# Decoder round trip split in two, mask rows copied by VectorE, batch 1's rope on VectorE, weight loads in three passes

## The diff under test

The decoder's store and its turned loads become two calls, in stages 1 and 3 instead of both in stage 4. The mask rows of the third slot are copied by VectorE instead of by two DMA transfers of ScalarE's queue. Batch 1's cosine, split and both sines run on VectorE (the first two were GpSimd's). MATS is loaded by the sync queue at the start, and W12, W12N and VDEC in stages 1, 2 and 3 at tick 8 instead of all at the start of stage 1. Some operations change their places in TensorE's and ScalarE's order: decode, the turn of the first half's maxima (tick 11 instead of 10), v and out products, modulation, and the products of the tail. The diff, cut:

```diff
@@ -253,6 +252,7 @@
             sp.dma_start(X[:, 2 * L:], xT[:, 2 * L:]).then_inc(in_x, 16)
+            sp.dma_start(MATS[:, :], mats).then_inc(in_mats, 16)
 
@@ -271,10 +271,8 @@
                 sp.wait_ge(scratch[b % 2], 64 * (b // 2 + 1))
-                if s < 2:
-                    sp.wait_ge(rows_set, 2 * (s + 1))
-                else:
-                    sp.wait_ge(third_set, 32)
+                if b < SLOTS:
+                    sp.wait_ge(rows_set, 2 * (b + 1))
                 if b >= SLOTS:
@@ -297,10 +295,13 @@
 
-            def turn_decoded():
+            def store_decoded():
 
...
                 sp.dma_start(SCRU, UDEC[:, :]).then_inc(dec_scratch, 16)
+
+            def turn_decoded():
+
                 sp.wait_ge(dec_scratch, 16)
@@ -316,7 +317,9 @@
                     store_parts(s + 3)
-                if s == B - 4:
+                if s == 1:
+                    store_decoded()
+                if s == 3:
                     turn_decoded()
@@ -488,20 +491,20 @@
             y_product(1)
-            decode(0)
             v_product(0)
             qk_product(1)
+            decode(0)
             y_product(2)
             v_product(1)
+            qk_product(2)
             decode(1)
-            qk_product(2)
-            decode(2)
             scores_for_max(0, 0)
...
             scores_for_max(0, 4)
+            decode(2)
             scores_for_max(0, 5)
@@ -518,8 +521,8 @@
                         qk_product(s + 3)
-                    if tick == 6 and tail:
-                        turn_heads(s - 1)
+                    if tick == 11:
+                        turn_max(s + 1, 0)
                     scores_for_max(s + 1, tick)
@@ -531,12 +534,12 @@
                         turn_out(s - 1)
-                    if tick == 6 and front:
+                    if tick == 6 and tail:
+                        turn_heads(s - 1)
+                    if tick == 8 and tail:
+                        out_product(s - 1)
+                    if tick == 8 and front:
                         v_product(s + 3)
-                    if tick == 9 and tail:
-                        out_product(s - 1)
-                    if tick == 10:
-                        turn_max(s + 1, 0)
                     scores(s, tick)
@@ -589,60 +592,60 @@
             pv(B - 2, 1, 1)
+            turn_max(B - 1, 1)
             scores(B - 1, 0)
+            scores(B - 1, 1)
             decode_weights()
-            turn_max(B - 1, 1)
-            scores(B - 1, 1)
-            turn_out(B - 2)
             scores(B - 1, 2)
             scores(B - 1, 3)
+            turn_out(B - 2)
             scores(B - 1, 4)
+            scores(B - 1, 5)
             o2_product(0)
-            scores(B - 1, 5)
+            turn_heads(B - 2)
             scores(B - 1, 6)
-            turn_heads(B - 2)
             scores(B - 1, 7)
...
             out_product(B - 2)
+            scores(B - 1, 9)
             o2_product(1)
-            scores(B - 1, 9)
             scores(B - 1, 10)
+            scores(B - 1, 11)
             h_product(0, 0)
-            scores(B - 1, 11)
             pv(B - 1, 0, 0)
...
             h_product(0, 1)
+            turn_out(B - 1)
+            f_product(0, 0)
             h_product(0, 2)
-            turn_out(B - 1)
+            f_product(0, 1)
             h_product(0, 3)
-            f_product(0, 0)
             turn_heads(B - 1)
...
             h_product(1, 1)
-            f_product(0, 1)
             out_product(B - 1)
...
             f_product(0, 2)
+            o2_product(3)
             f_product(0, 3)
-            o2_product(3)
+            h_product(2, 1)
+            h_product(2, 2)
             f_product(1, 0)
-            h_product(2, 1)
             f_product(1, 1)
+            h_product(2, 3)
             f_product(1, 2)
-            h_product(2, 2)
-            h_product(2, 3)
             f_product(1, 3)
+            f_product(2, 0)
             h_product(3, 0)
             h_product(3, 1)
+            f_product(2, 1)
             h_product(3, 2)
-            f_product(2, 0)
             h_product(3, 3)
-            f_product(2, 1)
             f_product(2, 2)
@@ -650,16 +653,13 @@
         def _(act):
-            def copy_rows():
-                act.wait_ge(rows_set, 2)
-                act.dma_start(QS[2][MROW + 2:, :, :], QS[0][MROW + 2:, :, :]).then_inc(third_set, 16)
-                act.dma_start(KS[2][MROW:, :, :], KS[0][MROW:, :, :]).then_inc(third_set, 16)
-
-            def load_ffn():
-                act.dma_start(MATS[:, :], mats).then_inc(in_mats, 16)
-                act.dma_start(VDEC[:, :], vdec).then_inc(in_vdec, 16)
-                act.dma_start(W12[:, :, :], w12).then_inc(in_ffn, 16)
-                act.dma_start(W12N[:, :, :], w12n).then_inc(in_ffn, 16)
+            def load_ffn(n):
+                if n == 0:
+                    act.dma_start(W12[:, :, :], w12).then_inc(in_ffn, 16)
+                if n == 1:
+                    act.dma_start(W12N[:, :, :], w12n).then_inc(in_ffn, 16)
+                if n == 2:
+                    act.dma_start(VDEC[:, :], vdec).then_inc(in_vdec, 16)
 
@@ -774,49 +774,48 @@
             take_qk(0)
-            copy_rows()
             demodulate(1)
+            modulate(2)
             part1(0)
-            modulate(2)
             take_qk(1)
+            demodulate(2)
+            modulate(3)
             take_v(0)
+            part1(1)
             take_decoded(0)
-            demodulate(2)
             take_v(1)
-            part1(1)
             take_decoded(1)
             take_qk(2)
+            take_v(2)
             take_decoded(2)
-            take_v(2)
             take_max(0, 0)
...
             part1(2)
-            modulate(3)
             for s in range(B - 1):
...
                 for tick in range(12):
+                    if tick == 0 and s + 4 < B:
+                        modulate(s + 4)
+                    if tick == 0 and s == 5:
+                        signs()
                     if tick == 0 and s == 6:
                         mean_magnitudes()
-                    if tick == 0 and s == 1:
-                        load_ffn()
                     if tick == 0:
...
                         demodulate(s + 3)
-                    if tick == 3 and s == 5:
-                        signs()
                     if tick == 4 and front:
...
                         take_heads(s - 1)
-                    if tick == 7 and front:
+                    if tick == 8 and 0 < s < 4:
+                        load_ffn(s - 1)
+                    if tick == 9 and front:
                         take_v(s + 3)
-                    if tick == 7 and s + 4 < B:
-                        modulate(s + 4)
-                    if tick == 10:
+                    if tick == 11:
                         take_max(s + 1, 0)
@@ -833,8 +832,8 @@
             take_out(B - 2)
+            exponent(B - 1, 1)
             take_max(B - 1, 1)
-            exponent(B - 1, 1)
             exponent(B - 1, 2)
@@ -849,9 +848,9 @@
             hidden(0, 1)
+            take_heads(B - 1)
             hidden(0, 2)
             hidden(0, 3)
-            take_heads(B - 1)
             hidden(1, 0)
@@ -873,7 +872,7 @@
             def cosine(b):
-                if b == 1:
+                if b == 2:
                     pool.wait_ge(in_rope, 16)
@@ -907,8 +906,6 @@
 
-            cosine(1)
-            split(1)
             cosine(2)
@@ -945,12 +942,11 @@
 
-            def set_rows(i):
-                if i == 0:
+            def set_rows(i, side):
+                if i == 0 and side == 0:
                     dve.wait_ge(in_rows, 16)
-
-                for S, R in ((QS, ROWSQ), (KS, ROWSK)):
-                    v.tensor_copy(S[i][:, :, :], R.unsqueeze(1).to_broadcast([P, H, L])).then_inc(rows_set, 1)
+                S, R = ((QS, ROWSQ), (KS, ROWSK))[side]
+                v.tensor_copy(S[i][:, :, :], R.unsqueeze(1).to_broadcast([P, H, L])).then_inc(rows_set, 1)
 
@@ -958,9 +954,11 @@
 
-            def cosine_first():
-                dve.wait_ge(in_rope, 16)
-                dve.wait_ge(qk_sb, 2)
+            def cosine(b):
+                if b == 0:
+                    dve.wait_ge(in_rope, 16)
+                dve.wait_ge(qk_sb, 2 * b + 2)
+                wait(dve, rope_ready, b)
                 v.tensor_tensor(RC[:, :, :], QK[:, :, :], ROPE[:, 0, :].unsqueeze(1).to_broadcast([P, 2, L]),
@@ -1018,14 +1016,15 @@
 
-            def split_first():
-                dve.wait_ge(part1_made, 1)
-                v.tensor_tensor(REST[:, :, :], RP[:, 0, :, :], PARTS[:, 0, 0, :, :], ALU.subtract) \
+            def split(b):
+                dve.wait_ge(part1_made, b + 1)
+                wait(dve, part_made, 3 * b)
+                v.tensor_tensor(REST[:, :, :], RP[:, b, :, :], PARTS[:, b, 0, :, :], ALU.subtract) \
                     .then_inc(part_made, 1)
-                dve.wait_ge(part_made, 1)
```

(26 more changed lines are left out.)

## What the kernel has to compute

```python
y   = clip(einsum(x * styles, weight) * dcoefs + bias, -256, 256)
q, k, v = heads(y @ Wq.T + bq), heads(y @ Wk.T + bk), heads(y @ Wv.T + bv)
q, k = rope(q), rope(k)
att = softmax(where(tril, q @ k.T / sqrt(8), -inf))
x   = x + (att @ v) @ Wo.T + bo
U   = (cond @ W_dec + b_dec).reshape(B, 129, 30)
p   = U @ V                                   # per batch: 128 x 128 weight and a bias row
o   = x @ p[:, :128] + p[:, 128]
h   = gelu(o @ binarize(w1).T + b1)
out = x + h @ binarize(w2).T + b2
```

## Baseline

| what | value |
|---|---|
| median of three runs | 174.82 us (174.2 to 175.29) |
| profiled execution, own time | 174.84 us |
| profiled execution, span of the core | 173.0 us |
| PE busy | 146.1 us, 84% of the span |
| DVE busy | 110.1 us, 64% |
| ACT busy | 102.9 us, 59% |
| POOL busy | 59.6 us, 34% |
| mean granted TensorE clock | 0.961 |
| moved by DMA | 17.71 MB, mean 102 GB/s |

### Profiler output for the unedited kernel

How to read it: one execution, slowest core, us unless ns; L and a number is a source line. 1 busy time by engine, 2 the same in 40 slices (tenths; PEclk the granted TensorE clock), 3 DMA queues, 4 the chain that set the end, 5 groups by cost and what they waited for, 6 DMA issues and landing times.

```text
span 173.0 us, 4167 instructions
## 1 busy us (share of the span) xinstructions
PE 146.1 (84%) x1587; PEld 106.7 (62%) x1590; DVE 110.1 (64%) x216; ACT 102.9 (59%) x213; POOL 59.6 (34%) x60
## 2 busy tenths in 40 slices
PE   1579807859979879999989998399999999999992
PEld 1336306448859748958959957378879766454471
DVE  0376765965939876966957958374964582627352
ACT  3243540077939847958949939368946686644600
POOL 7000399242971970773872872400000000000000
PEclk9999996987999999999999999969998799999999
DMA  4999748633858383813632834370000000000303
GB/s 93 236 356 204 177 130 176 146 72 97 179 143 269 112 156 101 166 46 89 148 100 72 164 72 102 85 136 3 6 2 5 3 4 0 0 0 3 118 10 115
DMA packets 14802, 17.71 MB, mean 102 GB/s; under 512 B 2166, under 2 KB 12006, under 8 KB 14612
## 3 DMA queue, kind: packets, MB, share of 16 engines
q1 hardware_dynamic: 14086, 14.82, 34.6%
q10 hardware_dynamic: 696, 2.62, 5.9%
HBM read 10.64 MB, written 5.37 MB: 93 GB/s over the span
## 4 chain that ended last, share of the span: by engine, by line
PE 36%; POOL 22%; issue 12%; DMA 11%; DVE 5%; ACT 5%; SPq 5%; ACTq 1%; POOLq 0%; DVEq 0%
PE PSM L582 6%; POOL RS L887 6%; PE PST L564 4%; POOL REST L901 4%; POOL PARTS L907 4%; PE POUT L440 3%; DMA QS<-NM 3%; DVE MX L989 3%; POOL RC L880 3%; POOL RP L895 3%; PE PIN L551 3%; ACT PARTS L696 3%; DMA parts<-PARTS 2%; POOL PARTS L904 2%; PE PSM L387 2%
## 5 line engine op out<-in xcount | busy, mean ns | idle before, releaser
L989 DVE TENSOR_REDUCE MX<-PSM 128x2 f32<-128x512 f32 (+1 forms) x96 | 61.4, 684 | 25.5 <-PE PSM L387 24.9
L711 ACT ACTIVATE PX<-PST 128x512 f32<-128x512 f32 x96 | 52.1, 593 | 9.9 <-PE PST L418 8.2
L387 PE MATMUL PSM<-KS,QS 128*128 128x128 bf16 x256 | 35.8, 229 | 7.0 <-DMA KS<-parts 6.7
L387 PEld LDWEIGHTS PSM<-KS,QS 128*128 128x128 bf16 x256 | 22.2, 102 | 10.4 <-DMA KS<-parts 8.1
L417 PE MATMUL PST<-QS,KS 128*128 128x128 bf16 x128 | 22.6, 229 | 4.8 <-DMA QS<-NM 4.8
L385 PE MATMUL PSM<-KS,QS 65*128 65x128 bf16 x128 | 22.7, 231 | 0.4 <-DVE MX L989 0.4
L418 PE MATMUL PST<-QS,KS 65*128 65x128 bf16 x128 | 22.6, 229 | 0.0
L440 PE MATMUL POUT<-PX,VA 128*32 128x256 f32 x256 | 20.1, 386 | 2.3 <-ACT PX L711 2.3
L880 POOL TENSOR_TENSOR RC<-QK,ROPE 128x512 f32<-128x512 f32 x7 | 9.4, 1336 | 32.7 <-ACT QK L689 32.7
L417 PEld LDWEIGHTS PST<-QS,KS 128*128 128x128 bf16 x128 | 12.9, 103 | 6.9 <-DMA QS<-NM 5.3
L737 ACT ACTIVATE NM<-PIN 16x256 bf16<-16x256 bf16 x16 | 5.8, 365 | 17.2 <-PE PIN L400 17.1
(11 more groups left out here) (109 smaller groups left out, 242.2 us busy)
## 6 DMA issues: line engine op xcount, KB each, us to landing
parts<-PARTS SPq DMA_DIRECT2D x32, 128.0 KB, 2.2
KS<-parts SPq DMA_DIRECT2D x16, 128.0 KB, 3.7
QS<-parts SPq DMA_DIRECT2D x16, 128.0 KB, 3.8
QS<-parts SPq DMA_DIRECT2D x16, 64.0 KB, 3.5
KS<-parts SPq DMA_DIRECT2D x16, 64.0 KB, 3.7
PX<-wdec SPq DMA_DIRECT2D x1, 967.5 KB, 8.0
X<-xT SPq DMA_DIRECT2D x1, 768.0 KB, 10.9
outT<-PX SPq DMA_DIRECT2D x3, 256.0 KB, 2.4
```

Of the source, the lines that this page charges most:

```text
L387: m = mm(out[:, at:at + P], QS[s][:, h, q], KS[s][:, h, q], start=True, stop=True)
L711: nc.scalar.activation(PX[:, 6 * (b % 2) + u // 2, 512 * (u % 2):512 * (u % 2) + 512], PST[(12 * b + u) % 3][:, :], ACT.Exp, scale=float(D ...
L989: v.tensor_reduce(MX[:, b % 2, t, h0:h0 + nh], PSM[(12 * b + n) % 3][:, :].rearrange("p (h k) -> p h k", h=nh), AX.X, ALU.max) \
```

## A guess before measuring

TensorE is nearly always busy in the attention stages, so only its stops and slower clock yield time: 174.8 - 4.4 (decoder) - 2.9 (front) + 0.8 (loads, later maxima) = 168.3 us, range 165.5 to 172.0.

## Measured

The changed kernel takes 166.32 us (median of four, 164.64 to 168.32) against 175.06 us (174.2 to 176.14) for the kernel before. The profiled execution is the fastest of the four: it took 164.64 us with a span of 162.8 us, 10.2 us shorter than before, where the medians differ by 8.7 us.

A forecast was written before the change was run, and what follows sets the result against it.

The forecast's parts named there:

- the weight loads: Stages 1 and 2: two loads that landed in 5.3 us and more, issued while stacks load; part of 0.8 us lost.
- the tail: End of the kernel: its reordered operations were counted as nothing.
- The decoder: Stage 4: moving the store two stages ahead takes the sync queue's wait off the chain; 4.4 us gained.
- 2.7 us of wait: Stage 4: about 3.3 us of store and load issues on the chain; only 0.7 us remains, in stage 3.
- 1.7 us of slow clock: From 111 to 120 us: TensorE's mean granted clock of 0.81 over 9 us, counted as 1.7 us gained.
- The front: Before the attention stages: faster store of batch 0's parts and earlier start of batch 1's stack; 2.9 us gained.
- the store of the first parts: Front: without the mask rows' DMA, batch 0's store drops from 4.13 us towards the median 2.2 us; 1.9 us gained.
- batch 1's rope: Front: on VectorE it starts batch 1's stack earlier; perhaps 1 us gained where batch 1 is waited for.
- the later turn of the maxima: Attention stages: it uses up slack; part of 0.8 us lost, at worst 0.7 us in each of six stages.

## Afterwards

### Why the prediction was right in direction and too small

A gain of 6.5 us was forecast (168.3 us, range 165.5 to 172.0); the medians differ by 8.7 us and the profiles by 10.2 us. The main cause is the wait that the sync queue held in front of a row of maxima. Before, that queue stored the decoded weights, waited 2.60 us for the landing and issued the turned loads, and only then the maxima for which TensorE stood still: a stop of 3.52 us, and behind it the granted clock at 0.50 (1.2 instead of 2.4 GHz) in the window from 113 to 115 us. From the profile before, TensorE's wait (us in all, times, longest) and that window (length; PE, PEld, DVE, ACT, POOL busy; clock, DMA, GB/s):

```profile
PE PST L417 <- DMA QS<-NM: 3.5, 1, 3.5
...
113.00:115.00 2.00, 2.00 (x14) 1.23 (x14) 1.24 (x4) 0.74 (x2) 0.00 (x0) 0.50 0.89 141
```

Stage 5 fell from 15.75 to 10.84 us. With the store and the turn put back in one place alone the kernel took 171.88 us (171.01 to 172.71) against 166.32 us (164.64 to 168.32), and its stages 4 and 5 were 5.27 us longer. The Trainium skill, page "TensorE: Matmul & The Clock Gate", section "Part 1: The HAM clock gate", has the array idle at half rate and released by activity. The traces agree in part: the half clock is there behind the stop and gone where the stop is gone, but while TensorE stood still, from 108 to 110 us, the granted clock still read 1.00; it read 0.50 only after work had resumed at 111.1 us.

Two steps of the prediction failed: the weight loads, priced as a loss where they were a gain (2.2 us off), and the tail, counted as nothing where it gained 1.6 us. Point by point:

- **The decoder, forecast 4.4 us (2.7 us of wait, 1.7 us of slow clock).** Measured 4.27 us net. Stage 5 gained 4.91 us: TensorE's idle time there fell by 3.58 us and its busy time by 1.33 us, the clock's part. Stage 4 gave back 0.64 us, because the turned loads still stand ahead of a row of maxima there: their two issues took 1.91 us and TensorE waited 0.95 us. So the wait was worth 2.9 us and the clock 1.3 us. The mechanism was right, and the two terms' errors cancel. What stage 4 loses follows those two issues: in the five kernels that turn there they took 0.94, 0.95, 1.74, 1.91 and 2.26 us, and the stage 11.50, 11.51, 11.98, 12.14 and 12.50 us; in the two that turn later it took 11.49 and 11.50 us. Stage 5 took 10.84 to 11.46 us in those five, so the changed kernel's profile is the best of them and the gain there is 4.3 to 4.9 us.
- **The front, forecast 2.9 us (1.9 us for the store of the first parts, 1 us for batch 1's rope).** Measured 2.9 us between the two profiles, and 1.9 to 2.9 us by the five kernels that share the changed front, up to the end of stage 0. That the sum came out is partly luck. The mechanism of the first term, 1.29 MB of copies that slow the store, was right and bigger than forecast: the store took 2.33 us less and started 1.57 us earlier, mostly because its issues on the sync queue were shorter (two pairs of 0.91 and 1.09 us instead of 1.98 and 2.66 us). Of these 3.90 us the stack's loads took back 0.35 us and the stretch behind the first score 0.64 us. With the copies put back alone the front was 4.7 us longer; 2.2 us of that came by another path, since they also delayed the load of X, which the new order needs earlier. Before, that order wasn't there, so less of it showed. The forecast's 1 us for batch 1's rope can't be told from the spread of the fronts (with the cosine and split back on GpSimd the front was 0.3 to 1.3 us longer). The Trainium skill, page "DMA: Bandwidth & Descriptors", section "Issuing engines are not separate DMA queues", says that transfers started by different engines run on the same 16 DMA engines and interleave; the trace agrees, as copies on ScalarE's queue stretched the sync queue's store from 1.80 to 3.59 us.
- **The weight loads and the later turn of the maxima, forecast 0.8 us lost.** This is the first step that failed, by its sign. Stage 1 gained 1.43 us and stages 2 and 3 stayed within 0.01 us of 25.48. The forecast priced the loads where they went and not where they had been: as one burst they already held up a row of maxima (wait 0.6 us) and a stack (1.2 us) in stage 1. With the burst put back alone both waits returned (1.3 and 1.0 us) and stage 1 took 14.76 us against 12.73 us. The later turn was not put back alone; no stage of the attention got longer by more than 0.03 us except stage 4, whose loss is told above.
- **The tail, forecast nothing.** This is the second step: a change of order was put at nothing without a row to say so, and the tail gained 1.6 us. Two kernels with the old order at the full clock took 11.59 and 11.60 us where five with the new order took 11.16 or 11.17 us, so the order is worth 0.43 us. The other 1.17 us are a fall of the granted clock to 0.50 from 133 to 136 us in the profile of before. It returned neither with the old order alone nor with the old order and the stop together (one profile each), although the same 18 products of the decoder's weights stand ahead of that place, and TensorE is busy around them, both in the profile with the fall and in the one with the stop and the old order, without it. What brought it stays open; it may belong to that one execution.

The sum by measured terms is 4.27 + 2.92 + 1.43 + 1.58 = 10.2 us of the span, where 6.5 us were forecast: the missing 3.7 us are the loads (2.2 us) and the tail (1.6 us), less a little on the decoder. It compares one profile of each kernel, and the one after is the fastest of four executions; between the medians the gain is 8.7 us. Not put back alone, and so not priced, are the order of TensorE's and ScalarE's work inside the stages and in the front, and the earlier load of MATS (the identity and the output projection's weights).

### What to carry to other kernels

Price a wait in a queue that issues in order by what stands behind it, not by what it moves (here 121 KB, and 5.27 us): split such a round trip so that the wait finds its transfer landed, and don't put the second half ahead of an urgent transfer either. When a burst of loads is spread out, first price what the burst holds up where it is. Count a DMA copy inside the core's memory as traffic against every transfer and every issue on a critical path beside it; an engine with time to spare there can do the copy. A forecast that comes out by its sum can still be wrong in its terms: compare them one by one.

### What the runs showed that was not expected

- Two DMA copies (640 and 624 KB, 1.29 MB) cost the front 4.7 us in the changed order; the two VectorE copies that replace them took 1.22 us each and were done before VectorE's first reduction could start.
- The granted clock in the front falls at places and for times that differ between kernels with the same front: stage 0 took 12.72 to 12.85 us in four of them (at a clock of 0.98 in the changed kernel), but 13.78 us at 0.87 with the burst, which is issued only later. Differences of 1 us in the front of single profiles are therefore not evidence.
- The two issues of the turned loads took 0.81 us in the kernel before, 0.95 us in the changed kernel with the burst and 1.91 us in the changed kernel: the issue time on the sync queue isn't a constant, and where a row of maxima stood behind it TensorE waited with it (0.95 us at 1.91 us, 1.31 us at 2.26 us).
